# Causal entries of a capped attention: written by GpSimd behind the exponential, in place of a mask product on TensorE

### What does this kernel compute?

```python
att = jnp.einsum('bhqd,bhkd->bhqk', q, k) / math.sqrt(D)
causal = jnp.tril(jnp.ones((t, t), bool))
att = jnp.where(causal[None, None], att, -jnp.inf)
att = SOFT_CAP * jnp.tanh(att / SOFT_CAP)      # SOFT_CAP = 50
att = jax.nn.softmax(att, axis=-1)
y = jnp.einsum('bhqk,bhkd->bhqd', att, v)
```

### What was edited?

The 512 mask products are gone. After the exp of a segment, one `affine_select` of GpSimd writes exp(-50) over the entries above the diagonal of that segment's diagonal blocks, in place: one block of 128 x 128 in four segments of a head, four blocks in the fifth. The weighing product waits for it beside the exp. GpSimd's list has the selections between the other work, one a segment.

```diff
+def causal(nc, tile, blocks, instead):
+    step = blocks[1] - blocks[0] if len(blocks) > 1 else 1
+    p = tile[:, :].rearrange("p (b n) -> p b n", n=P)[:, blocks[0]:blocks[-1] + 1:step, :]
+    return nc.gpsimd.affine_select(p, p, [[0, len(blocks)], [1, P]], ALU.is_ge, instead, base=0, channel_multiplier=-1)
...
+        self.diagonal = [[x for x, (kb, qb) in enumerate(seg) if kb == qb] for seg in self.SEG]
+        self.marks = [sum(1 for d in self.diagonal[:s + 1] if d) for s in range(self.NS)]
+        self.masked = S("masked")
...
+        def mask(g):
+            if self.diagonal[g % NS]:
+                pool.wait_ge(self.exp_done, g + 1)
+                causal(nc, self.Pb[g % self.NPB], self.diagonal[g % NS], E50).then_inc(self.masked, 1)
...
-        for n in range(self.NH - 2):
-            yield self.seg(n, 3)
-            prepare(n + 2)
+        for g in range(1, self.NH * NS + 1):
+            yield self.when(g)
+            mask(g - 1)
+            if g % NS == 3 and g // NS + 2 < self.NH:
+                prepare(g // NS + 2)
...
-                                        self.QT[:, n % 2, qb * P:(qb + w) * P], start=True, stop=qb != kb,
+                                        self.QT[:, n % 2, qb * P:(qb + w) * P], start=True, stop=True,
                                         skip_group_check=True)
-                if qb == kb:
-                    last = nc.tensor.matmul(dst[:, 0:P], self.ident[:, :], self.negk[:, :], start=False, stop=True,
-                                            skip_group_check=True)
...
             pe.wait_ge(self.exp_done, g + 1)
+            if self.diagonal[s]:
+                pe.wait_ge(self.masked, n * self.marks[-1] + self.marks[s])
```

More of the change, by code:

```diff
@@ L1005, in __init__ @@
         self.nc, self.norm, self.QK, self.V, self.SVT, self.Y, self.when = nc, norm, QK, V, SVT, Y, when
-        self.ident, self.identf, self.negk = consts
+        self.ident, self.identf = consts
         self.place = tile_places(self.NG)
@@ L1923, in build @@
         x_loaded = [ctx.enter_context(nc.semaphore(f"x_loaded{i}")) for i in range(NCH)]
-        front_consts = (ident, W["identf"], negk)
+        front_consts = (ident, W["identf"])
         with ExitStack() as c, Core(nc) as core:
@@ L2215, in batch @@
                 ahead = Front(nc, c, core, "next", raw, low, (xt_sent, 16), both("w0qkv"), Y0,
-                              (ident, identf, negk), e50, ROPE[0], lambda s: s)
+                              (ident, identf), e50, ROPE[0], lambda s: s)
                 with nc.Block() as block:
```

### What does the profiler show before the change?

How to read it: one execution, slowest core, us unless ns; L and a number is a source line. 1 busy time by engine, 2 the same in 40 slices (tenths; PEclk the granted TensorE clock), 3 DMA queues, 4 the chain that set the end, 5 groups by cost and what they waited for, 6 DMA issues and landing times. The chain is left out here.

```text
span 4258.8 us, 80709 instructions
## 1 busy us (share of the span) xinstructions
PE 3523.8 (83%) x31314; PEld 2519.5 (59%) x31314; DVE 2382.2 (56%) x5530; ACT 1959.1 (46%) x3124; POOL 790.1 (19%) x1208
## 2 busy tenths in 40 slices
PE   0678979697997888969798788897989879797998
PEld 0455756465765565647576575564666557564676
DVE  4326558565454566755544545866454364585646
ACT  1684236443665324634366523563446643264331
POOL 2300112102220102120322011212032102122012
PEclk9898989798998798979899889897999879898899
DMA  8001000100211100010120100000012110001012
GB/s 305 13 21 60 6 1 1 53 2 31 70 39 41 60 6 1 1 53 1 46 77 26 61 30 6 2 26 27 1 68 66 46 60 6 1 2 43 1 53 94
DMA packets 52144, 160.29 MB, mean 38 GB/s; under 512 B 7718, under 2 KB 9128, under 8 KB 47176
## 3 DMA queue, kind: packets, MB, share of 16 engines
q1 hardware_dynamic: 51784, 155.41, 10.2%
HBM read 132.71 MB, written 22.68 MB: 36 GB/s over the span
## 5 line engine op out<-in xcount | busy, mean ns | idle before, releaser
L725 DVE TENSOR_REDUCE a_MX<-a_S 128x1 f32<-128x512 f32 (+2 forms) x864 | 452.2, 552 | 111.5 <-PE a_S L546 64.7
L669 ACT ACTIVATE a_P<-a_S 128x1024 f32<-128x1024 f32 (+1 forms) x360 | 336.9, 938 | 334.0 <-PE a_O L580 161.2
L1269 ACT ACTIVATE next_a_P<-next_bank 128x1024 f32<-128x1024 f32 (+1 forms) x240 | 225.3, 939 | 237.9 <-PE next_bank L1197 196.9
L542 PE MATMUL a_S<-a_KT,a_QT 96*128 96x512 bf16 (+2 forms) x864 | 304.9, 363 | 29.3 <-DVE a_MX L725 16.6
L516 PE MATMUL a_S<-a_QT,a_KT 99*128 99x128 bf16 (+6 forms) x1680 | 314.7, 281 | 0.6 <-ACT a_P L669 0.6
L580 PE MATMUL a_O<-a_P,a_Vh 128*32 128x128 f32 (+1 forms) x5184 | 263.7, 279 | 0.1
L1276 ACT ACTIVATE next_a_P<-next_a_P 128x1024 f32<-128x1024 f32 (+1 forms) x240 | 231.4, 966 | 0.0
L2619 POOL TENSOR_TENSOR h_hl<-h_g,h_hh 128x512 fp32r<-128x512 f32 (+1 forms) x102 | 130.9, 1284 | 453.5 <-DVE h_hh L119 453.5
L580 PEld LDWEIGHTS a_O<-a_P,a_Vh 128*32 128x32 f32 (+1 forms) x5184 | 173.1, 118 | 46.5 <-issue 26.3
L1221 PE MATMUL next_bank<-next_a_P,next_a_Vh 128*32 128x128 f32 x3456 | 151.0, 290 | 54.6 <-ACT next_a_P L1276 38.6
L542 PEld LDWEIGHTS a_S<-a_KT,a_QT 96*128 96x128 bf16 x864 | 86.1, 100 | 171.9 <-DVE a_MX L725 100.9
(11 more groups left out here) (1137 smaller groups left out, 10040.2 us busy)
## 6 DMA issues: line engine op xcount, KB each, us to landing
h_shares<-gates SPq DMA_DIRECT2D x48, 256.0 KB, 4.4
f3uph<-cut_wup_h SPq DMA_DIRECT2D x12, 768.0 KB, 6.0
f3upl<-cut_wup_l SPq DMA_DIRECT2D x12, 768.0 KB, 7.3
f_w0f<-tern_w0f SPq DMA_DIRECT2D x6, 1024.0 KB, 6.8
f3dnh<-cut_wdn_h SPq DMA_DIRECT2D x15, 384.0 KB, 3.4
f3dnl<-cut_wdn_l SPq DMA_DIRECT2D x15, 384.0 KB, 4.0
X<-in_x SPq DMA_DIRECT2D x8, 512.0 KB, 3.6
out_tokens<-X SPq DMA_DIRECT2D x8, 512.0 KB, 2.6
```

What stands on the lines that cost most here:

```text
L542: last = nc.tensor.matmul(dst, QT[0:ROWS, u, 0, qb * P:(qb + 1) * P], KT[0:ROWS, u if kper else 0, 0, a * P:e * P], start=True, stop=(e <= ...
L669: nc.scalar.activation(Pb[(u * NS + s) % NPB][:, 0:w], src[:, 0:w], ACT.Exp, scale=50.0 if cap else scale).then_inc(exp_done, 1)
L725: nc.vector.tensor_reduce(MX[:, qb, (a // 4):(a // 4) + 1], S1[(u * NC + ci) % 2][:, 0:(e - a) * P], AX.X, ALU.max).then_inc(mx_taken, 1)
L1269: nc.scalar.activation(self.Pb[g % self.NPB][:, 0:w], self.Sp[g % 2][:, 0:w], ACT.Tanh, scale=0.25 / 50.0).then_inc(self.tanh_done, 1)
```

### How long did it take before?

| what | value |
|---|---|
| median of 3 runs | 4261.64 us |
| the profiled execution's own time | 4260.94 us |
| its span in the trace | 4258.8 us |
| TensorE matmul busy | 3523.8 us (83%) |
| ScalarE busy | 1959.1 us (46%) |
| GpSimd busy | 790.1 us (19%) |
| mask products L1201 in the trace | 128 with `first_`, 384 with `next_` |
| first scores to last weighing, `first_` | 149.7 to 287.0 us |
| idle time of TensorE before L1221 that ended with exp, `first_` | 30.1 us, 62 times |
| the same, `next_`, all three passes | 38.6 us, 21 times |

### What happened to the run time?

New time over old: 1.0077, so slower.

The changed kernel takes 4297.91 us (median of 4, 4295.24 to 4302.38) against 4264.42 us of the kernel before, measured beside it. The ratio is 1.0077, 95% interval 1.0057 to 1.0097: slower by 33.5 us. The profiled execution took 4297.46 us, its span is 4295.4 us.

What follows compares the result with a forecast made beforehand. ScalarE was taken to bound the first attention, TensorE the shared passes; 60 us waiting + 10 us first attention - 22 us products = about +48 us, less a little: 4303 us, 8 times in 10 between 4250 and 4370 us.

Steps and rivals of the forecast that it cites:

- Slower, because a step was put between exp and weighing: Whole kernel: a selection step of about 0.6 us between exp and weighing; slower by over 0.3%, chance 0.68.
- One product takes 0.06 us of the stream, and 21 to 23 us come off TensorE in the shared passes: Three shared passes: 384 mask products removed at 0.06 us each, about 21 to 23 us off TensorE, the limit there.
- TensorE waits 0.25 us more per segment in the shared passes, 60 us together: Shared passes: queued selections and small misses make TensorE wait an estimated 0.25 us in each of 240 segments, 60 us.
- the shortest distance seen between exp and weighing, 0.39 us: Shared pass: exp ended at 1135.78, its weighing began at 1136.17, so only 0.39 us were free for about 0.6 us.
- two of five selections would stand behind a subtraction of the experts: Shared passes: GpSimd works in order; its subtraction delays the selection in some two of five segments, holding TensorE for 0.6 us.
- The first attention loses about 10 us, a delay of 0.6 us just using up ScalarE's slack: First attention: next tanh's scores stand behind the delayed weighing; 0.6 us uses up ScalarE's slack, costing another 10 us or so.
- 0.43 had been taken: Selection of one 128 x 128 block on GpSimd: 0.43 us, as its other operation that size; more for four blocks.
- 0.2 together had been taken, from no row: Hand-off of the selection between exp and weighing: 0.2 us, an estimate; with the selection about 0.6 us.
- The sum: Whole kernel: 60 + 10 - 22 = about +48 us, less a little for overlap with existing idle time: 4303 us.

### Why the direction was right and the sum only came out near

The change cost 33.5 us, and the main cause is the first attention, the one that runs without the experts and that ScalarE bounds. It grew by 23.6 us (133.1 to 156.7); with the mask products put back there alone it took 133.1 us again and the whole kernel 4277.55 us instead of 4297.91. The selection stands between exp and weighing, the next scores stand behind the weighing in TensorE's list, and the next tanh needs those scores. ScalarE, which had no gap there before but the one at its start, waited 18.8 us in 33 new waits; another 4.7 us are records of its instructions that no longer overlap. The prediction had put most of the loss into the three shared passes, in which TensorE also does the experts of the batch before; they lost only 9.5 us together. About half of the 23.6 us is the selection's place in GpSimd's list: with the preparation of the next heads moved away from it the stage took 144.7 us. The rest is the step itself and is still there then. A part of both, by an estimate at most 2 us at the start of the stage, goes over TensorE's granted clock, which was 0.50 there (150 to 160 us) against 0.83 before, after TensorE had stood waiting for 1.00 and 1.03 us; the prediction had no such term.

Point by point:

- **Slower, because a step was put between exp and weighing.** Right. With the weighing a segment later in both kernels, changed and unchanged take the same time within the noise (4243.34 and 4244.44 us, four runs of each), where at the old distance they differ by 33.5 us.
- **One product takes 0.06 us of the stream, and 21 to 23 us come off TensorE in the shared passes.** The price of one was right: with the selection in both, TensorE was busy 225.01 us in a pass with the products and 218.54 without, 6.5 us for 128 of them. What came off the end was half of it: with products and selection together a pass took 252.3 us, without the products 248.8, so 3.5 us a pass and 10.5 in all. TensorE reached the wait for the selection that much earlier.
- **TensorE waits 0.25 us more per segment in the shared passes, 60 us together.** This is the step that failed most. The selection cost 6.7 us a pass (245.6 us before, 252.3 with products and selection together), 20 us together, 0.08 us per segment. The estimate leaned on the shortest distance seen between exp and weighing, 0.39 us, and on the assumption that two of five selections would stand behind a subtraction of the experts. In the trace after, TensorE waited for a selection only 15 times in a pass, 12.7 us in all; before it had waited 12.7 us for exp in the same pass, 7 times, of which 7.0 us in 2 waits are still there.
- **The first attention loses about 10 us, a delay of 0.6 us just using up ScalarE's slack.** Under-sized by more than half: 23.6 us. The delay was nearly right where nothing queued: 0.58 us from the end of exp to the weighing, 0.06 before, so 0.52 us more. The selection is 0.29 us of it (0.43 had been taken), the two hand-offs 0.14 and 0.15 us (0.2 together had been taken, from no row). In most segments it did fit the slack. But each head has one segment of half length, whose tanh takes 0.60 us and not 1.02, and there it did not fit: with the queue removed ScalarE waited 0.26 us there, and a head took 9.10 us against 8.45, half of the difference at that place. And the queue on GpSimd was looked for only in the shared passes. In the first attention the preparation of two heads ahead, 1.4 us, and 3.4 us when keys and values are in it, stood in front of one selection of each head: up to 2.82 us of standstill, heads of 9.40 us, and of 10.7 to 12.4 us with keys.
- **The sum.** Forecast were +60, +10 and -22 us, less a little; measured +20, +23.6 and -10.5 us, which makes +33. That the total was near is luck: 40 us too much for the waiting stood against 14 us too little in the first attention and 11 us too much given back for the products.

The Trainium skill's page "Perfetto Trace Analysis", section "Optimization Strategy", asks to look for the gaps on the most contended engine of each regime and for the instruction that ends them. The traces agree: on ScalarE in the first attention new gaps make 18.8 of the 23.6 us, on TensorE in a shared pass the waits before weighing rose from 18.0 to 25.4 us, more than the missing products gave back, and the two regimes had to be read apart.

### What carries over to other kernels?

Work moved off one engine into a chain between two others is paid where the receiving engine's list and the chain have the least slack, so read the slack stage by stage, at the shortest tile of the loop, and list everything that engine already has in its queue at that point. If the consumer runs in order, give the new step room by letting it run one tile later: here that took the loss of 33.5 us away. And run such a control on the old kernel too, since the room may be worth something by itself (17 us here, by the medians). Look at the granted clock as well: at the start of the first attention it was lower in each of the three kernels in which TensorE had the new waits there.

### What was not expected of the hardware?

- GpSimd's selection is quick, as quick as its copy of 128 x 128 (0.29 us): 0.29 us on 128 x 128 and 0.64 us on 128 x 512, f32, in place, where its subtraction of two operands takes 0.43 and 1.28 us on the same sizes. That is (0.64 - 0.29) / 384 = 0.9 ns per further element against (1.28 - 0.43) / 384 = 2.2 ns. The Trainium skill, "GPSIMD Engine Reference", section "Elementwise — side-by-side cycle accounting", gives 1.03 cycles per element for a body bound by the read and write ports and about 2.6 for two inputs, at 1.2 GHz; by these it would be 0.86 and 2.2 ns, an estimate, and the traces agree; whether the selection is such a body no run shows.
- Weighing a segment later helped the kernel before by 17 us. Its trace had shown 5.3 us a pass in which TensorE, at the first weighing of a head, waited for VectorE to take the last head's output (7 waits of up to 0.8 us). With the later weighing this wait does not appear, and a pass, from its first scores to its last weighing, became 3.4 us shorter (253.4 to 250.0), 10 us in three passes; the other 7 us lie within the spread of the four runs (4238 to 4254 us). That the wait is the cause was not tried by itself.
